# Peer retrieval as one program over 16 token tiles, with ScalarE making three of a tile's four wide one-hots

## The chip, the cores and the metric

The kernel runs on one core of a Trainium2 chip. The metric is the device time in microseconds, the median of several runs. The core's engines run side by side, each in the order of its own program, and wait for each other through semaphores: TensorE (PE in the rows, PEld for its weight loads) multiplies matrices into eight banks of PSUM; VectorE (DVE), ScalarE (ACT) and GpSimd (POOL) do elementwise work; SyncE (SP) starts transfers.

## The reference

Six layers add to a residual `x` of 4 x 512 x 256. The change touches only the last, the peer retrieval:

```python
xn = _rmsnorm(x, norm_w)
q = (xn @ w_q.T).reshape(b, t, H, 2, DK)
sim1 = jnp.einsum('bthd,hkd->bthk', q[..., 0, :], keys[:, :, 0, :])
sim2 = jnp.einsum('bthd,hkd->bthk', q[..., 1, :], keys[:, :, 1, :])
s1, i1 = jax.lax.top_k(sim1, K)
s2, i2 = jax.lax.top_k(sim2, K)
all_idx = (i1[..., :, None] * NKEYS + i2[..., None, :]).reshape(b, t, H, K * K)
all_sc = (s1[..., :, None] + s2[..., None, :]).reshape(b, t, H, K * K)
fs, pk = jax.lax.top_k(all_sc, K)
fi = jnp.take_along_axis(all_idx, pk, axis=-1)
wd = expert_down[fi]
wu = expert_up[fi]
hidden = jax.nn.gelu(jnp.einsum('btd,bthkd->bthk', xn, wd), approximate=False)
hidden = hidden * jax.nn.relu(fs)
return jnp.einsum('bthk,bthkd->btd', hidden, wu)
```

Its input is the layer norm of `x`. There are 8 heads, 64 keys of each of two kinds, so 4096 experts; each token picks 8 per head, 64 places in all.

## The kernel before

The 2048 tokens are 16 tiles of 128, four to a block (one sequence of the batch). Nothing is gathered. For each tile the kernel multiplies with all 4096 experts and weighs the result with a matrix that is zero outside the chosen 64 places of a token.

`peer_stage` first folds the query weights and the keys into `w_sim` (L2435, L2444). Then `peer_block(new, old)` makes the lists of the four tiles of block `new` and does the expert work of block `old`. It is called with (0, none), in a hardware loop with (b, b - 1) for b = 1 to 3, and with (none, 3). Each call ends in a barrier of all engines.

Lists of a tile: TensorE's similarities (L2514) are copied by ScalarE (L2581) into `sims`. VectorE's `make_lists` picks the 8 best of each head and kind (MAX8, FIND_INDEX8), their 64 sums, the 8 best sums, the two keys of each (`pick`, three operations for each kind), and writes three rows of 64 values for a token into `twice` (L2680): the place inside an expert tile, the tile, and the weight. TensorE turns them (L2526), ScalarE stores them (L2568) in `turned`. At the end of a block GpSimd copies them to `turned_old` and splits the weights into three bf16 parts, `w_parts`.

Expert work of a tile: eight down steps (L2478; two banks of PSUM take turns, so step m waits for gelu m - 2), each with a gelu by ScalarE into `act_h` (L2560). The weights come in four rounds of 16 tokens in each half of the partitions. In a round VectorE makes a narrow one-hot of the expert tile, `hot_tile` (L2690, 128x512), and a wide one of the place, `hot_part` (L2693, 128x2048); GpSimd multiplies the narrow one with the three weight parts, `hot_w` (L2607, three operations); TensorE forms the outer products (L2493, 96 matmuls); VectorE weighs `act_h` with them (L2705, two operations). Each of these buffers has two slots, by round. After four rounds the up product (L2505, 32 matmuls) sums over the experts and VectorE adds it to `x_res` (L2711).

Order on TensorE, with a block ahead: the outer products of a round of tile q, then two down steps of tile q + 1. All four tiles' similarities stand in the rounds of the block's first tile. On VectorE the whole of `make_lists(q)` stands behind the four rounds of tile q. ScalarE's work there is gelus and copies alone.

## Time and profile before

| | us |
|---|---|
| median of 3 runs | 3109.64 |
| lowest and highest | 3105.54 and 3119.89 |
| the profiled execution | 3115.9 |
| its span | 3114.1 |
| TensorE matmul busy | 2478.7 (80%) |
| VectorE busy | 1779.8 (57%) |
| ScalarE busy | 942.3 (30%) |
| GpSimd busy | 1163.7 (37%) |
| mean granted TensorE clock | 0.907 |

The busy shares are means over six layers. The stage of the change runs from 2296 us to 3105 us of the span, and the 2 MB of the result are stored behind it. In the rows a time stands first, from the span's start, then a duration, the engine, the line of the kernel, the operation, the tile written and the tiles read, the shapes and the count; brackets give idle time of the engine before the row and what ended it. TensorE's matmul of f32 shows as two records for each instruction.

### The profile page before, as it was taken

The numbers are of one execution on the slowest core, as the hardware profiler recorded it, in microseconds if no ns is written. First come the engines' busy times: TensorE is split into PE (matmuls) and PEld (weight loads), VectorE is DVE, ScalarE is ACT, GpSimd is POOL, SyncE is SP. The second block draws the span as 40 slices with busy tenths as digits, with TensorE's granted clock in tenths as the row PEclk, the third lists the DMA queues.
The fourth block names the chain that finished last, engine by engine and source line by source line (L and its number), as shares of the span: only waits on it lengthen the run. The fifth ranks groups of instructions, "written<-read, shape, count | busy, mean of one in ns | idle before, by whom it ended". The sixth has DMA issues, their size and how long they took to land. (4 is left out here: it accounts for less than half of the span.)

```text
span 3114.1 us, 54954 instructions
## 1 busy us (share of the span) xinstructions
PE 2478.7 (80%) x21854; PEld 1922.4 (62%) x21854; DVE 1779.8 (57%) x4141; ACT 942.3 (30%) x1781; POOL 1163.7 (37%) x827
## 2 busy tenths in 40 slices
PE   4798888858882679897478889599973978979796
PEld 2566666646662667786435556366652877868696
DVE  2668686744535824432246766323228796968854
ACT  2665647303431022221135545222211202111010
POOL 0678787950000045443252330000001544544453
PEclk9999999989995899998779999799976989989898
DMA  2000101021001079999731110512000000000000
GB/s 95 23 28 28 42 14 55 1 72 43 1 2 41 1 267 326 310 332 230 236 98 36 52 42 2 196 45 78 7 1 1 2 2 2 2 2 2 2 2 29
DMA packets 100601, 214.14 MB, mean 69 GB/s; under 512 B 14708, under 2 KB 55928, under 8 KB 97912
## 3 DMA queue, kind: packets, MB, share of 16 engines
q1 hardware_dynamic: 78776, 151.95, 14.0%
q0 software_dynamic: 16528, 53.17, 6.1%
q10 hardware_dynamic: 5040, 5.47, 0.5%
q8 instruction: 177, 2.90, 0.4%
q14 instruction: 80, 0.66, 0.1%
HBM read 181.01 MB, written 29.53 MB: 68 GB/s over the span
## 5 line engine op out<-in xcount | busy, mean ns | idle before, releaser
L2607 POOL TENSOR_TENSOR pr_hot_w<-pr_hot_tile,pr_w_parts 128x512 bf16<-128x512 bf16 x192 | 324.5, 1715 | 259.8 <-DVE pr_hot_tile L2690 259.8
L541 DVE TENSOR_TENSOR_SCAN ssm_h<-ssm_dA,ps 128x1024 f32<-128x1024 f32 x128 | 290.8, 2279 | 143.0 <-PE ps L247 122.2
L516 POOL TENSOR_TENSOR ssm_h<-ssm_h,ssm_c_all 128x1024 f32<-128x1024 f32 x128 | 309.8, 2420 | 155.0 <-DVE ssm_h L541 154.8
L2154 POOL DMA_INDIRECT moe_xg<-x_rows_scratch,moe_token_row x192 | 187.6, 977 | 324.6 <-PE ps L2170 187.1
L247 PEld LDWEIGHTS ps<-ssm_diag_b,ssm_uT 128*128 128x128 f32 x2048 | 252.4, 195 | 57.2 <-issue 44.0
L2478 PE MATMUL ps<-pr_xT_old,pr_down 128*128 128x128 f32 x2048 | 251.3, 284 | 26.8 <-issue 17.3
L2478 PEld LDWEIGHTS ps<-pr_xT_old,pr_down 128*128 128x128 f32 x2048 | 244.5, 199 | 34.6 <-issue 33.6
L247 PE MATMUL ps<-ssm_diag_b,ssm_uT 128*128 128x128 f32 x2048 | 255.5, 279 | 9.7 <-DVE ssm_h L541 9.7
L2186 PE MATMUL ps<-moe_xgT,moe_weights 128*128 128x128 f32 x1536 | 200.2, 286 | 61.5 <-DMA moe_weights<-L_ffn_experts_dram 53.5
L2505 PE MATMUL ps<-pr_up,pr_act_h 128*128 128x256 f32 x1024 | 233.5, 390 | 9.4 <-DVE pr_act_h L2705 9.4
L2186 PEld LDWEIGHTS ps<-moe_xgT,moe_weights 128*128 128x128 f32 x1536 | 187.0, 199 | 73.0 <-issue 43.5
L2505 PEld LDWEIGHTS ps<-pr_up,pr_act_h 128*128 128x128 f32 x1024 | 199.5, 196 | 38.2 <-DVE pr_act_h L2705 9.8
L2705 DVE TENSOR_TENSOR pr_act_h<-pr_act_h,ps 128x512 f32<-128x512 f32 x128 | 149.0, 1210 | 109.6 <-PE ps L2493 109.5
L383 ACT ACTIVATE ssm_dA<-ssm_dt,ssm_a_neg 128x511 f32<-128x511 f32 x256 | 169.4, 712 | 136.5 <-DVE ssm_h L541 136.4
L258 PE MATMUL ps<-ssm_h,ident 128*128 128x512 f32 x256 | 141.6, 637 | 65.8 <-POOL ssm_h L522 65.8
L1370 POOL DMA_INDIRECT sa_back<-y_rows_scratch,slot_row x128 | 127.6, 997 | 162.8 <-DVE x_res L1387 91.6
L2299 DVE TENSOR_TENSOR moe_hid<-moe_gate,ps 128x256 f32<-128x256 f32 x96 | 40.4, 421 | 257.6 <-ACT moe_gate L2251 255.8
L2560 ACT ACTIVATE pr_act_h<-ps 128x512 f32<-128x512 f32 x128 | 76.5, 597 | 332.3 <-PE ps L2478 332.3
L522 POOL TENSOR_TENSOR ssm_h<-ssm_h 128x512 f32<-128x512 f32 x128 | 172.9, 1351 | 0.0
L2693 DVE TENSOR_TENSOR pr_hot_part<-pr_iota,pr_turned_old 128x2048 bf16<-128x2048 f32 x64 | 146.9, 2295 | 0.0
L1314 ACT ACTIVATE sa_probs<-sa_probs,sa_top 128x128 f32<-128x128 f32 (+3 forms) x256 | 128.6, 552 | 50.5 <-DVE sa_top L1432 50.4
L1201 PE MATMUL ps<-ident,sa_probs 128*128 128x128 f32 x640 | 111.1, 295 | 33.5 <-DVE sa_pT L1442 20.3
(335 smaller groups left out, 4426.8 us busy)
## 6 DMA issues: line engine op xcount, KB each, us to landing
moe_weights<-L_ffn_experts_dram SPq DMA_DIRECT2D x192, 384.0 KB, 5.9
y_rows_scratch<-moe_y SPq DMA_DIRECT2D x96, 256.0 KB, 6.3
ssm_c_all<-xdbl_scratch SPq DMA_DIRECT2D x16, 1024.0 KB, 4.7
ga_cT<-ctx_T_dram SPq DMA_DIRECT2D x4, 1601.0 KB, 6.4
ca_cT<-ctx_T_dram SPq DMA_DIRECT2D x4, 1601.0 KB
ca_cN<-ctx_dram SPq DMA_DIRECT2D x4, 1536.0 KB
sa_flipped<-rel_rows_scratch SPq DMA_DIRECT2D x1, 4096.0 KB, 17.0
pr_down<-L_ffn_down_T_dram POOLq DMA_DIRECT2D x1, 4096.0 KB, 24.0
```

Source lines behind the costliest of these rows:

```text
L247: last = pe.matmul(ps[:, HS * (s % 2) + i, q * P:(q + 1) * P], uT[:, d, q, :], diag_b[:, HS * part + i, q, :], start=True, stop=True)
L383: last = act.activation(dA[:, s % RING, i, 1:T], dt[:, b % 2, d, 1:T], ACT.Exp, scale=a_neg[:, d, HS * part + i:HS * part + i + 1])
L516: pool.tensor_tensor(hs, hs, c_all[:, HS * part:HS * (part + 1), :], ALU.mult)\
L522: pool.tensor_tensor(h[:, s % RING, 0, :], h[:, s % RING, 0, :], h[:, s % RING, 1, :], ALU.add)\
L541: dve.tensor_tensor_scan(h[:, s % RING, :, :].rearrange("p s t -> p (s t)"), dA[:, s % RING, :, :].rearrange("p s t -> p (s t)"), ps[:, HS ...
L2154: pool.indirect_dma_start(xg[:, i % RX, :], None, x_rows[:, :], bass.IndirectOffsetOnAxis(ap=token_row[:, i:i + 1], axis=0))\
L2186: last = pe.matmul(ps[:, 2 + u % 2, n * P:(n + 1) * P], weights[:, (2 * u + a) % RW, (m * KC + c) * FF:(m * KC + c + 1) * FF], xgT[:, u % ...
L2478: last = pe.matmul(ps[:, 2 + n % 2, i * P:(i + 1) * P], down[:, c, ED * n + i, :], xT_old[:, c, q * P:(q + 1) * P], start=(c == 0), stop=( ...
L2505: last = pe.matmul(ps[:, 1, (q % 2) * D:(q % 2 + 1) * D], act_h[:, q % 2, i, :], up[:, i, :], start=(i == 0), stop=(i == ET - 1))
L2607: last = pool.tensor_tensor(hot_w[:, r % 2, part, :, :], hot_tile[:, r % 2, :, :], w_parts[:, part, q, c * CG:(c + 1) * CG].unsqueeze(2) . ...
L2693: dve.tensor_tensor(hot_part[:, r % 2, :, :], iota[:, :].unsqueeze(1).broadcast_to([P, CG, P]), turned_old[:, 0, q, cols].unsqueeze(2).bro ...
L2705: dve.tensor_tensor(hs, hs, ps[:, weight_bank(r, a), :].rearrange("p (t i) -> p t i", i=ET), ALU.mult).then_inc(sem("weighted"), 1)
```

## The change

`peer_block` and the loop are gone. One program runs over tiles t = -3 to 15, all unrolled. In iteration t an engine does, round by round (n = 0 to 3): the expert rounds of tile t; turning and storing the lists of tile t + 1 and its down steps; the list work of tile t + 2 on VectorE, cut into `largest`, `largest_sums`, `find_keys`, `write_lists`, one behind each round; the similarities of tile t + 3 in round 3. Once in four tiles the next block is normalised (`variances`, `mean_squares`, `rescale` on VectorE, `root` on GpSimd, during iterations 0, 4, 8) and turned (`turn_x`, `copy_xT`, during iterations 1, 5, 9). The copies `xT_old` and `turned_old` are replaced by second slots. `w_sim` is made in the same program. `ACT_ROUNDS = (1, 2, 3)` names the rounds whose wide one-hot ScalarE makes: 16 activations of Abs(c - i), then one Relu(1 - d) over all 2048 columns.

The core of the diff:

```diff
+ACT_ROUNDS = (1, 2, 3)
...
+                for t, live, t1, t2, t3 in tiles():
+                    for n in range(RN):
+                        if live:
+                            outer(t * RN + n)
+                        if n == 0 and t1 is not None:
+                            turn_lists(t1)
+                        if n in (1, 2) and begins(t) is not None:
+                            turn_x(begins(t), n - 1)
+                        if n == 3 and t3 is not None:
+                            similarities(t3)
+                        if t1 is not None:
+                            down_products(t1, range(n * STEPS, (n + 1) * STEPS))
+                    if live:
+                        up_products(t)
...
+                def store_turned(t):
+                    act.wait_ge(sem("lists_turned"), t + 1)
...
+                def part_one_hot(r):
+
+                    t, n = divmod(r, RN)
+                    act.wait_ge(sem("turned_stored"), 2 * (t + 1))
+                    if r >= 2:
+                        act.wait_ge(sem("outer_ready"), r - 1)
+                    for i in range(CG):
+                        c = n * CG + i
+                        last = act.activation(hot_part[:, r % 2, i, :], iota[:, :], ACT.Abs, scale=-1.0,
+                                              bias=turned[:, t % 2, 0, c:c + 1])
+                    last.then_inc(sem("part_distances"), 1)
+                    act.wait_ge(sem("part_distances"), act_rounds(r))
+                    hot = hot_part[:, r % 2, :, :]
+                    act.activation(hot, hot, ACT.Relu, scale=-1.0, bias=1.0).then_inc(sem("hot_part_act"), 1)
...
+                for t, live, t1, t2, t3 in tiles():
+                    for n in range(RN):
+                        if n == 0 and t1 is not None:
+                            store_turned(t1)
+                        if n in (1, 2) and begins(t) is not None:
+                            copy_xT(begins(t), n - 1)
+                        if live and n + 1 in ACT_ROUNDS:
+                            part_one_hot(t * RN + n + 1)
+                        if n == 3 and t3 is not None:
+                            store_sims(t3)
+                        if t1 is not None:
+                            gelu(t1, range(n * STEPS, (n + 1) * STEPS))
...
+                for t, live, t1, t2, t3 in tiles():
+                    for n in range(RN):
+                        if live:
+                            tile_weights(t * RN + n)
+                        if n == 1 and t1 is not None:
+                            split_weights(t1)
+                        if begins(t + 1) is not None and t >= 0:
+                            if n == 0:
+                                root(rstd, "var_ready", "rstd_ready", (t + 1 + LEAD) // QT)
+                            if n == 1:
+                                root(ssq, "ssq_ready", "rms_ready", (t + 1 + LEAD) // QT)
...
+                for t, live, t1, t2, t3 in tiles():
+                    for n in range(RN):
+                        r = t * RN + n
+                        if -1 <= r and r + 1 < NT * RN:
+                            one_hot(r + 1)
+                        if live:
+                            weigh(r)
+                        if n == 0 and t > 0:
+                            add_x(t - 1)
+                        if t2 is not None:
+                            (largest, largest_sums, find_keys, write_lists)[n](t2)
+                        if begins(t + 1) is not None and t >= 0 and n < 3:
+                            (variances, mean_squares, rescale)[n]((t + 1 + LEAD) // QT)
```

ScalarE before, in the loop body: gelus (L2560), copies of similarities (L2581) and the turned lists (L2568).

```order
L2560 ACTIVATE pr_act_h<-ps 128x512 x2
L2581 ACTIVATE pr_sims<-ps 128x512 x2
L2560 ACTIVATE pr_act_h<-ps 128x512 x4
L2568 ACTIVATE pr_turned<-ps 64x3x64 x2
L2560 ACTIVATE pr_act_h<-ps 128x512 x8
```

ScalarE after, one iteration with neither a block's norm nor its turn; L2580 stores the turned lists, L2608 and L2613 are the one-hot, L2567 the gelus, L2596 the similarities.

```order
L2580 ACTIVATE pr_turned<-ps 64x192 x2
L2608 ACTIVATE pr_hot_part<-pr_iota,pr_turned 128x128 x16
L2613 ACTIVATE pr_hot_part<-pr_hot_part 128x2048
L2567 ACTIVATE pr_act_h<-ps 128x512 x2
L2608 ACTIVATE pr_hot_part<-pr_iota,pr_turned 128x128 x16
L2613 ACTIVATE pr_hot_part<-pr_hot_part 128x2048
L2567 ACTIVATE pr_act_h<-ps 128x512 x2
L2608 ACTIVATE pr_hot_part<-pr_iota,pr_turned 128x128 x16
L2613 ACTIVATE pr_hot_part<-pr_hot_part 128x2048
L2567 ACTIVATE pr_act_h<-ps 128x512 x2
L2596 ACTIVATE pr_sims<-ps 128x512 x2
L2567 ACTIVATE pr_act_h<-ps 128x512 x2
```

Three one-hots now stand between the gelus, and the store of the turned lists stands ahead of the first.

TensorE after, the same iteration; L2483 are the outer products, L2533 the turned lists, L2465 the down steps, L2524 the similarities, L2494 the up product.

```order
L2483 MATMUL ps<-pr_hot_w,pr_hot_part 128x32 x96
L2533 MATMUL ps<-ident,pr_twice 128x128 x3
L2465 MATMUL ps<-pr_xT,pr_down 128x128 x16
L2483 MATMUL ps<-pr_hot_w,pr_hot_part 128x32 x96
L2465 MATMUL ps<-pr_xT,pr_down 128x128 x16
L2483 MATMUL ps<-pr_hot_w,pr_hot_part 128x32 x96
L2465 MATMUL ps<-pr_xT,pr_down 128x128 x16
L2483 MATMUL ps<-pr_hot_w,pr_hot_part 128x32 x96
L2524 MATMUL ps<-pr_w_sim,pr_xT 128x512 x4
L2465 MATMUL ps<-pr_xT,pr_down 128x128 x16
L2494 MATMUL ps<-pr_up,pr_act_h 128x256 x32
```

The lists are turned in round 0 instead of round 1, and one tile's similarities stand in round 3 of every tile instead of four tiles' in the first.

GpSimd before (L143 and L2597 are the two roots of a block, L2607 the products of all 16 rounds):

```order
L143 TENSOR_TENSOR pr_rstd<-pr_rstd,neg_half 128x4
L2597 TENSOR_TENSOR pr_ssq<-pr_ssq,neg_half 128x4
L2607 TENSOR_TENSOR pr_hot_w<-pr_hot_tile,pr_w_parts 128x512 x48
```

GpSimd after, in iterations 0, 4 and 8 (L2664 are the roots, L2644 the products of one round, L2656 to L2659 the split of the weights):

```order
L2644 TENSOR_TENSOR pr_hot_w<-pr_hot_tile,pr_w_parts 128x512 x3
L2664 TENSOR_TENSOR pr_rstd<-pr_rstd,neg_half 128x4
L2644 TENSOR_TENSOR pr_hot_w<-pr_hot_tile,pr_w_parts 128x512 x3
L2656 CAST pr_w_parts<-pr_turned 128x64
L2657 TENSOR_TENSOR pr_w_rest<-pr_turned,pr_w_parts 128x64
L2658 CAST pr_w_parts<-pr_w_rest 128x64
L2659 TENSOR_TENSOR pr_w_parts<-pr_w_rest,pr_w_parts 128x64
L2664 TENSOR_TENSOR pr_ssq<-pr_ssq,neg_half 128x4
```

The roots have moved from ahead of all products to behind those of round 0 and of round 1.

## Rows read from the trace of the kernel before

**Rows 1.** Stretches: length, each engine's busy us (instructions), granted clock, DMA.
```profile
core 0: us, PE busy (x) PEld busy (x) DVE busy (x) ACT busy (x) POOL busy (x), PEclk, DMA share, GB/s
2296.06:2396.54 100.48, 36.92 (x117) 23.72 (x117) 65.79 (x378) 10.94 (x23) 5.74 (x8) 0.58 0.00 0
2396.54:2581.62 185.08, 158.67 (x2356) 140.23 (x2356) 152.56 (x449) 30.04 (x52) 86.87 (x56) 0.91 0.01 2
```

**Rows 2.** Order of time, TensorE and ScalarE, tiles 0 and 1: start, duration.
```profile
2440.46 1.36 PE L2493 MATMUL ps<-pr_hot_w,pr_hot_part 64*128 64x32 bf16 x96
2441.76 3.70 PE L2514 MATMUL ps<-pr_w_sim,pr_xT 128*128 128x512 f32 x8
2445.29 3.73 PE L2478 MATMUL ps<-pr_xT_old,pr_down 128*128 128x128 f32 x32
2448.86 13.98 PE L2505 MATMUL ps<-pr_up,pr_act_h 128*128 128x256 f32 x64
...
2469.14 0.55 PE L2526 MATMUL ps<-ident,pr_twice 128*128 128x128 f32 x3
...
2469.72 0.68 ACT L2568 ACTIVATE pr_turned<-ps 64x192 f32<-64x192 f32 x2 [1.18 <-PE ps L2526]
```

**Rows 3.** Groups by shape, ScalarE, whole span: busy us, mean ns, idle before.
```profile
L449 ACT ACTIVATE ssm_diag_b<-ident,ssm_bT 128x128 f32<-128x128 f32 x256 | 77.7, 388 | 0.0
L2560 ACT ACTIVATE pr_act_h<-ps 128x512 f32<-128x512 f32 x128 | 76.5, 597 | 332.3 <-PE ps L2478 332.3
...
L1323 ACT ACTIVATE sa_pT<-ps 128x128 f32<-128x128 f32 x32 | 8.6, 267 | 18.3 <-PE ps L1201 18.1
...
L410 ACT ACTIVATE ssm_sz<-ssm_sz 128x2048 f32<-128x2048 f32 x4 | 7.6, 1892 | 0.0
```

**Rows 4.** Order of time, ScalarE in the first stage.
```profile
208.32 2.43 ACT L449 ACTIVATE ssm_diag_b<-ident,ssm_bT 128x128 f32<-128x128 f32 x8
```

**Rows 5.** Order of time, VectorE and GpSimd, one round of tile 1.
```profile
2459.30 0.68 DVE L2690 TENSOR_TENSOR pr_hot_tile<-pr_iota,pr_turned_old 128x512 bf16<-128x512 f32 x1
2459.90 2.29 DVE L2693 TENSOR_TENSOR pr_hot_part<-pr_iota,pr_turned_old 128x2048 bf16<-128x2048 f32 x1
...
2460.07 3.02 POOL L2607 TENSOR_TENSOR pr_hot_w<-pr_hot_tile,pr_w_parts 128x512 bf16<-128x512 bf16 x1 [18.70 <-DVE pr_hot_tile L2690]
...
2463.05 1.03 POOL L2607 TENSOR_TENSOR pr_hot_w<-pr_hot_tile,pr_w_parts 128x512 bf16<-128x512 bf16 x1
...
2464.25 2.36 DVE L2705 TENSOR_TENSOR pr_act_h<-pr_act_h,ps 128x512 f32<-128x512 f32 x2 [2.06 <-PE ps L2493]
```

**Rows 6.** Order of time, VectorE, the list work of one tile, where its parts begin.
```profile
2444.09 2.12 DVE L2639 MAX8 pr_s<-pr_sims 128x8 f32<-128x64 f32 x16
...
2449.48 0.23 DVE L2645 CAST pr_i8f<-pr_i 128x128 f32<-128x128 uint32 x1
...
2453.77 0.69 DVE L2662 TENSOR_TENSOR pr_sums<-pr_abf,pr_iota 128x512 f32<-128x512 f32 x1
...
2458.11 0.20 DVE L2671 TENSOR_SCALAR pr_lists<-pr_f 128x64 f32<-128x64 f32 x1
```

**Rows 7.** Order of time, VectorE, the norm of block 0; its waits are GpSimd's roots.
```profile
2311.26 1.41 DVE L118 BATCH_NORM_STATS2 pr_stats<-x_res 128x6 f32<-128x256 f32 x4 [17.16 <-PEq L75]
...
2314.40 1.38 DVE L126 TENSOR_SCALAR pr_sims<-x_res,pr_mv,pr_rstd 128x256 f32<-128x256 f32 x4 [1.12 <-POOL pr_rstd L143]
...
2318.98 1.67 DVE L2456 SCALAR_TENSOR_TENSOR pr_sims<-pr_sims,pr_ssq,pr_norm_w 128x256 f32<-128x256 f32 x4 [1.12 <-POOL pr_ssq L2597]
```

**Rows 8.** Order of time: first matmuls, first outer products, last sum of the stage.
```profile
2296.06 13.88 PE L2435 MATMUL ps<-pr_keys,pr_w_q 128*128 128x64 f32 x64 [2.43 <-PEq L75]
...
2414.96 1.36 PE L2493 MATMUL ps<-pr_hot_w,pr_hot_part 64*128 64x32 bf16 x96 [1.18 <-ACT pr_xT L164]
...
3104.98 0.42 DVE L2711 TENSOR_TENSOR x_res<-x_res,ps 128x256 f32<-128x256 f32 x1 [16.53 <-PE ps L2505]
```

**Rows 9.** Order of time, TensorE, a wait and what follows it.
```profile
2504.36 1.37 PE L2493 MATMUL ps<-pr_hot_w,pr_hot_part 64*128 64x32 bf16 x96 [1.82 <-issue]
...
2506.04 5.37 PE L2478 MATMUL ps<-pr_xT_old,pr_down 128*128 128x128 f32 x32
```

More of the change, by code:

```diff
@@ L2386, in peer_stage @@
     ps, sem = core.ps, core.sem
+    x = core.x
     with ExitStack() as ctx:
@@ L2432, in _, with down_products @@
             def _(pe):
+                def down_products(t, steps):
+                    for n in steps:
+                        m = t * NDOWN + n
+                        if m >= 2:
+                            pe.wait_ge(sem("gelu_done"), m - 1)
+                        for i in range(ED):
+                            for c in range(KC):
+                                last = pe.matmul(ps[:, 2 + n % 2, i * P:(i + 1) * P], down[:, c, ED * n + i, :],
+                                                 xT[:, (t // QT) % 2, c, (t % QT) * P:(t % QT + 1) * P],
+                                                 start=(c == 0), stop=(c == KC - 1))
+                        last.then_inc(sem("down_ready"), 1)
@@ new lines, in outer @@
+                def outer(r):
+                    if r % RN in ACT_ROUNDS:
+                        pe.wait_ge(sem("hot_part_act"), act_rounds(r))
+                    else:
+                        pe.wait_ge(sem("hot_part_dve"), dve_rounds(r))
+                    pe.wait_ge(sem("hot_w_ready"), r + 1)
+                    if r >= 2:
+                        pe.wait_ge(sem("weighted"), 2 * (r - 1))
+                    for i in range(CG):
+                        for part in range(PARTS):
+                            for a in range(2):
+                                s = slice(NK * a, NK * (a + 1))
+                                last = pe.matmul(ps[:, weight_bank(r, a), i * ET:(i + 1) * ET],
+                                                 hot_part[s, r % 2, i, :], hot_w[s, r % 2, part, i, :],
+                                                 start=(part == 0), stop=(part == PARTS - 1))
+                    last.then_inc(sem("outer_ready"), 1)
@@ new lines, in up_products @@
+                def up_products(t):
+                    pe.wait_ge(sem("weighted"), 2 * RN * (t + 1))
+                    if t >= 1:
+                        pe.wait_ge(sem("x_added"), t)
+                    pe.wait_ge(sem("sims_stored"), 2 * min(t + LEAD + 1, NT))
+                    for i in range(ET):
+                        last = pe.matmul(ps[:, 1, 0:D], act_h[:, t % 2, i, :], up[:, i, :],
+                                         start=(i == 0), stop=(i == ET - 1))
+                    last.then_inc(sem("up_ready"), 1)
@@ new lines, in similarities @@
+                def similarities(t):
+                    pe.wait_ge(sem("xT_ready"), KC * (t // QT + 1))
+                    if t >= LEAD:
+                        pe.wait_ge(sem("turned_stored"), 2 * (t - LEAD + 2) if t - LEAD + 1 < NT else 2 * NT)
+                    elif t:
+                        pe.wait_ge(sem("sims_stored"), 2 * t)
+                        pe.wait_ge(sem("turned_stored"), 2 * max(t - 1, 0))
+                    if t > LEAD:
+                        pe.wait_ge(sem("x_added"), t - LEAD)
+                    for a in range(2):
+                        for c in range(KC):
+                            last = pe.matmul(ps[:, a, :], xT[:, (t // QT) % 2, c, (t % QT) * P:(t % QT + 1) * P],
+                                             w_sim[:, c, a * BANK:(a + 1) * BANK],
+                                             start=(c == 0), stop=(c == KC - 1))
+                        last.then_inc(sem("sims_ready"), 1)
```

493 lines of the change are left out of this document (221 added, 272 removed).

## The prediction

> **What bounds the kernel now.** I read three views in this order: busy time by stretch, the order of time on each engine inside a tile, and the durations by shape. The change touches only the last stage, which runs from 2296 us to 3105 us. Its stretches [rows 1] are a start with almost no matmul work (100.5 us, TensorE 37 us busy), three loop bodies of four tiles (the first 185.1 us), and a last body. So a tile costs 46.3 us in the loop. TensorE's own work in a tile comes from one tile's rows [rows 2]: a round is an outer product of one-hots (1.3 us from start to start) and two steps of the down product (3.6 us from start to start, 3.73 by its own row; I take 3.7); once a tile come the similarities (3.53 us), the turned lists (0.4 us) and the up product (13.9 us). Four rounds and these make 37.8 us; the missing 8.5 us a tile are waits and block edges. VectorE carries 152.6 us of a loop body of 185.1 [rows 1], and its list work stands undivided between two tiles (15.2 us from 2444.09 to 2459.30) [rows 5, 6], so the next one-hots come late. ScalarE is busy for only 30 us of the body.
>
> **What the change removes.** First, the start. Before, lists of four tiles are made before the first outer product at 2414.96 [rows 8]; now of one. I rebuild it from rows. The folded weights end at 2310.6 as before (start 2296.06 [rows 8], 13.9 us of matmul, a copy of 0.6), and the norm now lies beside them. Two turns of x (1.0 us each at the lower clock, twice what a turn costs in rows 2) with a copy of 0.6 behind each take until 2314.1; the similarities take twice their 3.5 us at the lower clock, with the last copy 7.3 (2321.4), the list of tile 0 15.2 us (2336.7), its turn 0.5 us until the next matmul. Eight down steps with a cold start (16.2 us: from 2396.54 to 2414.96 [rows 1, 8], less 2.2 for turning x and its copies) and one tile's similarities (3.5) end at 2357. VectorE's first one-hot and GpSimd's product are ready at 2356.8. So the first outer product starts at 2357, 58 us sooner. Block ends and loop edges go too, but I don't credit them by themselves: I build the rest from tiles.
>
> Second, VectorE loses three of a tile's four wide one-hots, 2.29 us each [rows 5]. Third, the list work is cut into four pieces, one behind each round: 5.4, 4.3, 4.3 and 1.2 us [rows 6].
>
> **What it adds on ScalarE.** One wide one-hot is now 16 activations of 128x128 with a pointer operand, then a wait, then one of 128x2048. The nearest rows are the diagonals of the first stage: 0.39 us each, and eight of them in 2.43 us, so 0.29 us from start to start [rows 3, 4]. Sixteen take 15 x 0.29 + 0.39 = 4.8 us. The wide one takes 1.89 us [rows 3]. Together 6.7 us, against 2.29 on VectorE. Bounds: without the pointer's cost (0.267 us for a 128x128 from PSUM [rows 3], 0.12 less) it would be 4.8 us; with 0.1 us more for each wait, 6.9. I take 6.7, since the diagonals are the same shape with the same kind of operand.
>
> A rule of the Trainium skill speaks against this part: ScalarE: Activation LUTs, Rules for kernel authors, sends relu, add and the like to VectorE. The two durations above agree with it. By that rule the change pays only while ScalarE's time is free.
>
> **Is it free?** By sum, yes: 3 x 6.7 + 8 x 0.5 + copies, about 26 us of a tile. By order, no. ScalarE is strictly in order. In a tile it has: store the turned list of the next tile, one-hot of round 1, two gelus, one-hot of round 2, two gelus, one-hot of round 3, two gelus, two copies of similarities, two gelus. The first item waits for a turn that TensorE does only behind the tile's first outer product. So ScalarE sleeps through the up product and then stands in TensorE's way. Walk, with 0 at the start of the tile's first outer product:
> ScalarE stores the turned list from 1.9 to 2.5 (the turn ends at 1.85, the copy's row takes 0.68 [rows 2]); one-hot 1 until 9.2; two gelus until 10.1 [rows 3]; one-hot 2 until 16.8; two gelus until 17.8; one-hot 3 until 24.4. TensorE has two down steps until 5.4, waits, outer product 1 at 9.3, down steps until 14.4, waits, outer product 2 at 16.9, down steps until 22, waits, outer product 3 at 24.5. Then it is free: 1.3 + 3.5 + 3.6 + 13.9 = 22.3, so the period is 46.9 us. TensorE stands still for 3.9 + 2.5 + 2.5 = 9 us.
>
> VectorE and GpSimd don't bind there. VectorE: weighing (2.2) and x until 4.0, first list piece until 9.4, tile one-hot 2, weighing of round 1 until 13.0, second piece 17.3, weighing of round 2 at 18.3 to 20.6, third piece 24.9, one-hots of the next tile 27.8, weighing of round 3 until 30.0; the up product could start at 33.0. GpSimd's three products take 5.03 us beside VectorE's wide one-hot but the first alone takes 3.02 of these, another 1.03 [rows 5]: without the wide one-hot I take 3 x 1.03 = 3.1.
> SBUF — State Buffer of the Trainium skill (the part on the port pair that VectorE and GpSimd share) says that a VectorE instruction with two SBUF inputs locks out a GpSimd instruction that reads SBUF. The trace agrees, since the first product ends 1 us behind the wide one-hot. By this rule GpSimd's three products shrink to about 3 us in rounds 1 to 3; without it they stay at 5 and the tiles of the next paragraph cost some 4 us more.
>
> **Tiles 0, 4, 8** also normalise the next block. GpSimd's root of the variances stands between the products of rounds 0 and 1, and waits for VectorE's statistics (2.0 us [rows 7]), which stand behind the first list piece: ready at 11.4, root 1.0 us, product 1 until 15.6, outer product 1 at 15.7 instead of 9.3. VectorE then weighs round 1 (until 19.4), second piece (23.7), mean squares (3.5 us [rows 7], 27.1); GpSimd's second root waits for that (28.2) and product 2 ends at 31.3. Outer product 2 at 31.4, down steps to 36.5, outer product 3, similarities and down steps to 45. VectorE: weighing 35, third piece 39.4, rescale 1.7 [rows 7], one-hots 44.1, weighing 46.3; up product until 60.3. That is 13.4 us over a normal tile. **Tiles 1, 5, 9** turn the normalised x between outer product and one-hot, twice 1.6 us: 3.1.
>
> **Clock.** Behind a stall of 1.82 us the 32 down matmuls took 5.37 us [rows 9] instead of 3.73 [rows 2], at the lower of the two clocks. Behind the waits of rounds 1 and 2 such a loss hides under ScalarE; behind the one of round 3 it doesn't: 0 to 1.6 us a tile, I take 1.2, and 1.6 more in tiles 0, 4, 8, whose waits are 10 us.
>
> **Sum.** Thirteen normal tiles 610; tile 13 without similarities 44 (VectorE ends last), tile 14 43.4; tile 15 has no down steps, its one-hots 2 and 3 end at 8.1 and 14.8, outer product 3 and weighing at 18.7, then the last up product and its wait of 16.5 us [rows 8], so 35.3; three times 13.4 + 1.6 = 45; 9; clock 15 x 1.2 = 18. From first outer product to the last sum 805 us. Now that is 2414.96 to 3105.4, 690 us. So +115 there, -58 at the start: +57. The profiled execution, 3115.9 us with a span of 3114.1, would become 3173 and 3171; it stands 6 us over the median 3109.6, so the median becomes 3166.
>
> **Rivals.**
> (a) *TensorE bound.* ScalarE's work hides and nothing else waits: sixteen times the outer and up products (19.1), fifteen times down steps and turned lists (15.4), thirteen similarities and the turns of x make 586 us, the waits of the last tile 17, so 603 instead of 805: 2964 us. For it: 26 us of work against 38 a tile. Against: the order above; it needs a one-hot below 3.9 us. Chance 0.03.
> (b) *The other side: a cheap one-hot on ScalarE.* If its 128-wide activations run without the pointer's cost, 4.8 us instead of 6.7, each of 45 gives back 1.9: -86, so 3080 us. The forecast turns at 57 / 45 = 1.27 us, a one-hot of 5.4 us. Against it: 0.39 us in 256 diagonals. Chance 0.08.
> (c) *Only the normal tiles cost.* GpSimd's roots don't hold the products (45 less) and the clock stays high (18 less): 3103 us. Against: GpSimd is in order and the root stands ahead. Chance 0.09, with partly cheaper one-hots in it.
> (d) *More stalls than I walked*, of 2 us a tile, in VectorE's pieces behind GpSimd's products (each can hold a narrow one-hot back by 1.03 us) or at the lower clock: 3200 us. Chance 0.10.
> The forecast holds 0.70, between 3138 (no clock loss, roots 10 cheaper) and 3190 (0.1 us more for each wait, full clock loss).
>
> **Numbers.** About 0.5% (16 us) is what a measurement of this kernel can tell from no change. Faster is (a), (b) and a part of (c): 0.12. Same, 3094 to 3125: 0.09. Slower: 0.79. The range of 8 in 10 reaches from 3122 to 3200.
>
> **What would show it.** After: the first outer product near 2357; a tile of 47 to 49 us from outer product to outer product; three gaps on TensorE in each tile, released by ScalarE's one-hot; 16 activations in about 4.8 us; tiles 0, 4, 8 above 60 us with gaps released by GpSimd; VectorE with idle time in every tile. If the 16 take under 3.5 us, or the gaps in TensorE are missing, the forecast is wrong.

## The result, and the profile after

| kernel | median of its runs, us | ratio to the kernel before [95%] | stage in its profile, us |
|---|---|---|---|
| before | 3109.36 (3105.54 to 3119.89) | | 809.3 |
| changed | 3167.61 (3165.38 to 3177.95) | 1.0186 [1.0158, 1.0215] | 854.7 |

The change makes the kernel 58 us slower. "Stage" runs from the first matmul of the retrieval to the end of its last sum. Stretches of the profile after: what lies ahead of the stage, the stage, its start up to the first outer product, and tiles 0 to 3 (length, each engine's busy us with instructions, granted clock, DMA).

```profile
core 0: us, PE busy (x) PEld busy (x) DVE busy (x) ACT busy (x) POOL busy (x), PEclk, DMA share, GB/s
0.00:2302.78 2302.78, 1834.62 (x12367) 1357.31 (x12367) 1171.60 (x2358) 825.80 (x1574) 816.02 (x603) 0.91 0.28 91
2302.78:3157.45 854.67, 673.14 (x9488) 594.02 (x9488) 506.00 (x1736) 425.01 (x1021) 253.75 (x264) 0.89 0.01 2
2302.78:2362.63 59.85, 45.19 (x227) 36.34 (x228) 41.11 (x204) 13.49 (x23) 8.11 (x9) 0.73 0.00 1
2362.63:2569.82 207.19, 163.65 (x2356) 145.18 (x2356) 126.92 (x435) 105.69 (x255) 63.47 (x66) 0.91 0.01 2
```

And of the kernel before, ahead of the stage and in it:

```profile
0.00:2296.06 2296.06, 1825.28 (x12366) 1348.24 (x12367) 1168.25 (x2357) 825.76 (x1574) 816.48 (x603) 0.92 0.28 92
2296.06:3105.40 809.34, 653.42 (x9488) 574.14 (x9488) 611.53 (x1784) 116.53 (x207) 347.26 (x224) 0.88 0.01 2
```

Against [rows 8] the start is 59 us shorter, and against [rows 1] four tiles cost 207 us instead of 185. VectorE has 106 us less work in the stage, ScalarE 308 us more, and the stage is 45 us longer. The other 6.7 us between the two profiles lie ahead of it, in the same code, with TensorE 9.3 us longer busy on the same work.

The tile shows where the 45 us come from. TensorE, tile 2, in order of time (the rows that answer to [rows 2]):

```profile
2475.02 1.36 PE L2483 MATMUL ps<-pr_hot_w,pr_hot_part 64*128 64x32 bf16 x96
2476.32 0.55 PE L2533 MATMUL ps<-ident,pr_twice 128*128 128x128 f32 x3
2476.70 3.74 PE L2465 MATMUL ps<-pr_xT,pr_down 128*128 128x128 f32 x32
2484.38 1.38 PE L2483 MATMUL ps<-pr_hot_w,pr_hot_part 64*128 64x32 bf16 x96 [3.95 <-ACT pr_hot_part L2613]
2485.69 5.40 PE L2465 MATMUL ps<-pr_xT,pr_down 128*128 128x128 f32 x32
2492.10 1.36 PE L2483 MATMUL ps<-pr_hot_w,pr_hot_part 64*128 64x32 bf16 x96 [1.01 <-ACT pr_hot_part L2613]
...
2499.68 1.47 PE L2483 MATMUL ps<-pr_hot_w,pr_hot_part 64*128 64x32 bf16 x96 [2.45 <-ACT pr_hot_part L2613]
2501.07 4.46 PE L2524 MATMUL ps<-pr_w_sim,pr_xT 128*128 128x512 f32 x8
...
2508.95 13.98 PE L2494 MATMUL ps<-pr_up,pr_act_h 128*128 128x256 f32 x64
```

ScalarE in the same tile, up to the second one-hot:

```profile
2476.90 0.68 ACT L2580 ACTIVATE pr_turned<-ps 64x192 f32<-64x192 f32 x2 [14.99 <-PE ps L2533]
2477.60 4.79 ACT L2608 ACTIVATE pr_hot_part<-pr_iota,pr_turned 128x128 bf16<-128x128 f32 x16
2482.42 1.91 ACT L2613 ACTIVATE pr_hot_part<-pr_hot_part 128x2048 bf16<-128x2048 bf16 x1
2484.35 1.08 ACT L2567 ACTIVATE pr_act_h<-ps 128x512 f32<-128x512 f32 x2
2485.33 4.77 ACT L2608 ACTIVATE pr_hot_part<-pr_iota,pr_turned 128x128 bf16<-128x128 f32 x16
```

Read the two together. ScalarE sleeps 14.99 us through the up product, until the turned lists are there, and then three one-hots stand in a row with only two gelus between. TensorE's three gaps in the tile each end with one of them. The middle gap is the shortest, as the down steps ahead of it took 5.40 us: the granted clock over them was 0.69, against 1.00 over those of 3.74 us. The seven tiles with neither norm nor turn of x take 46.96 to 48.2 us. Tiles 0, 4 and 8 take 61.4, 61.1 and 61.7; TensorE in tile 0:

```profile
2362.63 1.37 PE L2483 MATMUL ps<-pr_hot_w,pr_hot_part 64*128 64x32 bf16 x96 [0.25 <-POOL pr_hot_w L2644]
...
2378.43 1.47 PE L2483 MATMUL ps<-pr_hot_w,pr_hot_part 64*128 64x32 bf16 x96 [10.38 <-POOL pr_hot_w L2644]
...
2394.50 1.47 PE L2483 MATMUL ps<-pr_hot_w,pr_hot_part 64*128 64x32 bf16 x96 [9.25 <-issue]
2395.89 5.90 PE L2465 MATMUL ps<-pr_xT,pr_down 128*128 128x128 f32 x32
```

and GpSimd there, whose root of 1.42 us waits for VectorE's variances, with the products of the next round behind it:

```profile
2373.86 1.42 POOL L2664 TENSOR_TENSOR pr_rstd<-pr_rstd,neg_half 128x4 f32<-128x4 f32 x1 [11.37 <-DVE pr_rstd L2776]
2375.25 3.04 POOL L2644 TENSOR_TENSOR pr_hot_w<-pr_hot_tile,pr_w_parts 128x512 bf16<-128x512 bf16 x3
```

The waits of the stage, added up by what ended them, with their count and the longest:

```profile
PE ps L2483 <- ACT pr_hot_part L2613: 98.5, 37, 4.8
PE ps L2483 <- issue: 48.7, 5, 10.7
PE ps L2483 <- POOL pr_hot_w L2644: 16.6, 3, 10.4
```

So the outer products wait 164 us in all. The "issue" ones end with a product of GpSimd as well: the wait of 9.25 us above ends at 2394.50, just behind the products that follow GpSimd's second root (from 2391.36).

### The profile page after: what moved, and what is told of

It is laid out like the page before. It is cut to its first block and busy times, and to the rows that moved or that the text cites. A ratio compares the mean times of both kernels' runs of the same rounds, so it can differ in the third digit from the quotient of the medians.

```text
span 3166.2 us, 55785 instructions
## 1 busy us (share of the span) xinstructions
PE 2507.8 (79%) x21854; PEld 1951.3 (62%) x21854; DVE 1677.6 (53%) x4093; ACT 1250.8 (40%) x2595; POOL 1069.8 (34%) x867
## 5 line engine op out<-in xcount | busy, mean ns | idle before, releaser
L2644 POOL TENSOR_TENSOR pr_hot_w<-pr_hot_tile,pr_w_parts 128x512 bf16<-128x512 bf16 x192 | 226.1, 1206 | 271.9 <-issue 210.1
L247 PEld LDWEIGHTS ps<-ssm_diag_b,ssm_uT 128*128 128x128 f32 x2048 | 258.5, 199 | 59.8 <-issue 44.1
L2465 PE MATMUL ps<-pr_xT,pr_down 128*128 128x128 f32 x2048 | 274.4, 299 | 0.0
L2465 PEld LDWEIGHTS ps<-pr_xT,pr_down 128*128 128x128 f32 x2048 | 268.1, 214 | 7.6 <-issue 6.7
L2608 ACT ACTIVATE pr_hot_part<-pr_iota,pr_turned 128x128 bf16<-128x128 f32 x768 | 229.3, 390 | 8.3 <-PE ps L2483 8.0
L2494 PE MATMUL ps<-pr_up,pr_act_h 128*128 128x256 f32 x1024 | 225.3, 381 | 2.8 <-DVE pr_act_h L2762 2.7
L2483 PE MATMUL ps<-pr_hot_w,pr_hot_part 64*128 64x32 bf16 x6144 | 89.3, 177 | 163.9 <-ACT pr_hot_part L2613 98.5
L2494 PEld LDWEIGHTS ps<-pr_up,pr_act_h 128*128 128x128 f32 x1024 | 194.3, 191 | 29.2 <-DVE pr_act_h L2762 3.2
L2483 PEld LDWEIGHTS ps<-pr_hot_w,pr_hot_part 64*128 64x128 bf16 x6144 | 83.1, 95 | 177.3 <-ACT pr_hot_part L2613 111.5
L2299 DVE TENSOR_TENSOR moe_hid<-moe_gate,ps 128x256 f32<-128x256 f32 x96 | 40.4, 421 | 260.1 <-ACT moe_gate L2251 259.6
```

Source lines behind the costliest of these rows:

```text
L247: last = pe.matmul(ps[:, HS * (s % 2) + i, q * P:(q + 1) * P], uT[:, d, q, :], diag_b[:, HS * part + i, q, :], start=True, stop=True)
L2465: last = pe.matmul(ps[:, 2 + n % 2, i * P:(i + 1) * P], down[:, c, ED * n + i, :], xT[:, (t // QT) % 2, c, (t % QT) * P:(t % QT + 1) * P], ...
L2483: last = pe.matmul(ps[:, weight_bank(r, a), i * ET:(i + 1) * ET], hot_part[s, r % 2, i, :], hot_w[s, r % 2, part, i, :], start=(part == 0) ...
L2494: last = pe.matmul(ps[:, 1, 0:D], act_h[:, t % 2, i, :], up[:, i, :], start=(i == 0), stop=(i == ET - 1))
L2608: last = act.activation(hot_part[:, r % 2, i, :], iota[:, :], ACT.Abs, scale=-1.0, bias=turned[:, t % 2, 0, c:c + 1])
L2644: last = pool.tensor_tensor(hot_w[:, r % 2, part, :, :], hot_tile[:, r % 2, :, :], w_parts[:, t % 2, part, c * CG:(c + 1) * CG].unsqueeze( ...
```

## The experiments

All times are medians; each ratio is to the kernel before on the same chip.

### Which half costs?

**The new program without ScalarE's part.**

```diff
-ACT_ROUNDS = (1, 2, 3)
+ACT_ROUNDS = ()
```

> The changed kernel with ACT_ROUNDS empty: the program over 16 tiles stays, VectorE makes all four wide one-hots of a tile again. My theory: the order of VectorE's pieces alone costs as much as ScalarE's chain. Walk of a normal tile with a wide one-hot of 2.29 us in each round and GpSimd's three products at 5 us: first list piece until 9.4, one-hots of round 2 until 12.3, weighing of round 1 14.5, second piece 18.8, one-hots 21.7, weighing 23.9, third piece 28.2, one-hots 31.1, weighing of round 3 33.3, so the up product at 33.4 and a period of 47 us; tiles 0, 4, 8 near 64 us. Whole: 3160 to 3180 us, no gain from taking ScalarE out. Rival, ScalarE's one-hots are the whole cost and the program over tiles is sound: a tile of 38 to 40 us, 3010 to 3050 us.

Measured: 3167.37 us, ratio 1.0190 [1.0164, 1.0216]; normal tiles 48.6 to 49.4 us. Taking ScalarE's one-hots out gains nothing, but it also gives VectorE three wide one-hots of 2.29 us a tile, so the run is not the changed kernel with ScalarE's cost alone removed. VectorE takes the place of ScalarE: outer product 1 of tile 2 comes without a wait, and outer product 2 waits for GpSimd's products, and these for the narrow one-hot, which stands behind the first piece of list work. VectorE, where that piece ends and the one-hots follow:

```profile
2473.72 2.13 DVE L2688 MAX8 pr_s<-pr_sims 128x8 f32<-128x64 f32 x16
...
2479.13 0.69 DVE L2746 TENSOR_TENSOR pr_hot_tile<-pr_iota,pr_turned 128x512 bf16<-128x512 f32 x1
2479.74 2.29 DVE L2750 TENSOR_TENSOR pr_hot_part<-pr_iota,pr_turned 128x2048 bf16<-128x2048 f32 x1
```

GpSimd and TensorE of the same kernel:

```profile
2479.95 4.97 POOL L2644 TENSOR_TENSOR pr_hot_w<-pr_hot_tile,pr_w_parts 128x512 bf16<-128x512 bf16 x3 [6.37 <-issue]
```

```profile
2485.03 1.46 PE L2483 MATMUL ps<-pr_hot_w,pr_hot_part 64*128 64x32 bf16 x96 [4.89 <-issue]
```

**ScalarE's part without the new program**, in the kernel before:

```diff
+                        if r % RN in ACT_ROUNDS:
+                            pe.wait_ge(sem("hot_part_act"), act_rounds(r))
+                        else:
+                            pe.wait_ge(sem("hot_part_ready"), r + 1 - act_rounds(r))
...
                                 store_turned(q - 1)
+                            if old is not None and n + 1 in ACT_ROUNDS:
+                                part_one_hot(q * RN + n + 1)
```

> The kernel before, with only the second part of the change: ScalarE makes the wide one-hots of rounds 1 to 3, ahead of the round's gelus; program, loop and blocks stay. My theory: in the tiles where TensorE had no wait (34.6 us) it now waits for the one-hots of rounds 2 and 3: outer product 3 at 20.7 to 22 instead of 15.6, so 5 to 6 us more in two tiles of a block, 11 in the first, nothing in the fourth: 20 us a loop body, 15 in the last block, 3175 to 3195 us. Rival, relief of VectorE (6.9 us a tile, 152.6 of 185.1 us busy in a body) shortens it: 3070 to 3090 us.

Measured: 3202.82 us, ratio 1.0314 [1.0281, 1.0347]. The direction was right; the median is 8 us above the range. Most of the miss lies in the first tile of a block, which grew from 47.82 to 63.96 us where I had put 11. So the program alone costs 61 us, the one-hots alone 98, and both together 58. That the two don't add up fits delays of VectorE and ScalarE that lie beside each other; the runs at the end of this part test it inside the new program.

**The changed kernel once more.**

> The changed kernel itself, once more on this chip, beside the three above: 3160 to 3175 us and a ratio of 1.018 to 1.020 against the kernel before. Its profile is for the stages ahead of the retrieval, which are the same code in all kernels: if the start of the retrieval lies 5 us or more from the 2302.78 us of the first profile, the difference that the first pair of profiles shows ahead of the retrieval is variation between executions and not the change. Otherwise the change does something to the earlier stages.

Measured: 3167.80 us, ratio 1.0186 [1.0167, 1.0205], stage 857.2 us from 2302.82. The start agrees with the first profile, so by the criterion set in the expectation the change would have a part in the earlier stages. I don't take that as shown: over all fourteen profiles the stage starts between 2280.05 and 2305.18 us, and kernels with this same program start it at 2284.8, 2292.5 and 2295.0. It stays open. So each median below can hold some microseconds from ahead of the stage, and where it matters I give the stage of the profile beside it.

### Is it the length of the one-hot, or its place?

**Length.**

```diff
-                    for i in range(CG):
-                        c = n * CG + i
-                        last = act.activation(hot_part[:, r % 2, i, :], iota[:, :], ACT.Abs, scale=-1.0,
-                                              bias=turned[:, t % 2, 0, c:c + 1])
+                    c = n * CG
+                    last = act.activation(hot_part[:, r % 2, :, :], iota[:, :].unsqueeze(1).broadcast_to([P, CG, P]),
+                                          ACT.Abs, scale=-1.0, bias=turned[:, t % 2, 0, c:c + 1])
```

> ScalarE's 16 activations of a one-hot replaced by one of 128x2048 with the same kind of operand (it uses one token's place for all 16 of a round, so the result is left wrong; all else stays). A one-hot on ScalarE falls from 6.7 to 3.9 us. My theory: ScalarE's chain binds in the changed kernel and VectorE's is next: outer product 3 comes at 21.1 by the narrow one-hot and GpSimd, weighing of round 3 ends at 28.9, period 42.8 instead of 47.7, whole 3095 to 3115 us. Rival, only ScalarE binds: 38 to 39 us a tile, 3030 to 3050 us. Rival, ScalarE isn't what TensorE waits for: 3160 to 3170 us.

Measured: 3110.36 us, ratio 1.0021 [1.0003, 1.0038]; normal tiles 43.8 to 45.7 us. ScalarE's one-hot is 3.9 us here:

```profile
2501.47 2.00 ACT L2607 ACTIVATE pr_hot_part<-pr_iota,pr_turned 128x2048 bf16<-128x2048 f32 x1
2503.50 1.91 ACT L2612 ACTIVATE pr_hot_part<-pr_hot_part 128x2048 bf16<-128x2048 bf16 x1
```

It is 2.8 us shorter, 45 times over, which would be 126 us if nothing else were late. Only 57 came (46 in the stage, 809.1 us). The kernel leaves out 15 of the 16 tokens' places in each of these one-hots, so its result is not the reference's; its time stands for a cheap one-hot. What ends the waits instead:

```profile
PE ps L2483 <- issue: 83.9, 24, 10.7
PE ps L2483 <- ACT pr_hot_part L2612: 18.1, 15, 1.4
```

GpSimd's products, behind VectorE's list work, are the next wait: in tile 2 (from 2448.37) VectorE's narrow one-hots start at 2457.87 and 2465.88, each right behind a piece of list work, and outer products 2 and 3 wait 1.75 and 1.82 us.

**Place of the first one-hot.** It goes ahead of the store of the turned lists, into the up product.

```diff
                     for n in range(RN):
+                        if n == 0 and live and 1 in ACT_ROUNDS:
+                            part_one_hot(t * RN + 1)
                         if n == 0 and t1 is not None:
...
-                        if live and n + 1 in ACT_ROUNDS:
+                        if n and live and n + 1 in ACT_ROUNDS:
                             part_one_hot(t * RN + n + 1)
```

> One swap on ScalarE: the one-hot of round 1 stands ahead of the store of the next tile's turned lists. The work is the same. My theory (the order, not the sum): the one-hot of round 1 now runs during the up product, outer product 1 comes at 5.2 instead of 9.3, one-hot 2 until 12.8, one-hot 3 until 20.5, period 42.9 instead of 47.7 in the 12 tiles that aren't 0, 4, 8: 3105 to 3120 us. Rival, ScalarE's sum of work (26 us of a tile) is what costs: no change, 3160 to 3170 us.

Measured: 3126.65 us, ratio 1.0064 [1.0038, 1.0089]; normal tiles 43.9 to 44.7 us where 42.9 was expected. The first gap is gone and two thirds of the loss with it (in the stage, 819.0 us, 36 of 45), with one change of order on ScalarE. TensorE in tile 3:

```profile
2502.85 1.36 PE L2483 MATMUL ps<-pr_hot_w,pr_hot_part 64*128 64x32 bf16 x96
...
2511.02 1.40 PE L2483 MATMUL ps<-pr_hot_w,pr_hot_part 64*128 64x32 bf16 x96 [3.04 <-ACT pr_hot_part L2613]
```

The median is 7 us above the range. The one-hot of round 2 now holds its outer product by 3.04 us, and at the end of tile 2 the up product waited 0.74 us for VectorE's weighing; the rest of the miss I didn't take apart.

### Tiles 0, 4 and 8

```diff
                         if begins(t + 1) is not None and t >= 0:
-                            if n == 0:
-                                root(rstd, "var_ready", "rstd_ready", (t + 1 + LEAD) // QT)
                             if n == 1:
+                                root(rstd, "var_ready", "rstd_ready", (t + 1 + LEAD) // QT)
+                            if n == 2:
                                 root(ssq, "ssq_ready", "rms_ready", (t + 1 + LEAD) // QT)
```

> GpSimd's two roots of a block each one round later in its program, behind the products of rounds 1 and 2. My theory: tiles 0, 4, 8 fall from 61.4 us to about 51, since only VectorE's extra 7 us is left: 3130 to 3142 us. Rival, VectorE's norm work itself makes these tiles long: 3160 to 3170 us.

Measured: 3138.46 us, ratio 1.0098 [1.0074, 1.0123]; tiles 0, 4 and 8 at 52.9, 53.2 and 53.2 us instead of 61.4, tiles 1, 5 and 9 at 52.1 instead of 51 to 52. The time is in the range, with these tiles 2 us longer than the 51 expected: the place of two GpSimd instructions of 1.4 us costs 29 us by the medians. In the profiles it is 25 us in the three tiles and 19 in the whole stage (836.1 us); the rest lies ahead of the stage, where this run doesn't show that the roots have a part.

**All three moves**: both of these, and in round 3 VectorE's weighing ahead of the next tile's one-hots.

```diff
-                        if -1 <= r and r + 1 < NT * RN:
+                        ahead = -1 <= r and r + 1 < NT * RN
+                        if ahead and n < 3:
                             one_hot(r + 1)
                         if live:
                             weigh(r)
+                        if ahead and n == 3:
+                            one_hot(r + 1)
```

> The changed kernel with three moves and no work changed: ScalarE's one-hot of round 1 ahead of the store, GpSimd's roots a round later, and VectorE's weighing of round 3 ahead of the next tile's one-hots. My theory: normal tile 42.7 (ScalarE's one-hot 3 at 20.5 binds), tiles 0, 4, 8 47 to 48 us: 3060 to 3075 us, faster than both kernels. Rival, the gains overlap (each shortens the same wait): 3100 to 3110 us.

Measured: 3088.70 us, ratio 0.9945 [0.9917, 0.9973], the first that is faster than the kernel before, but 14 us above my range. Normal tiles take 43.1 to 45.6 us, tiles 0, 4 and 8 51.7 to 53.0. The roots still wait for VectorE (the two of tile 4 for 7.65 and 7.55 us), and VectorE stands idle for 13 us beside the up product, with its longest list work right behind:

```profile
2643.08 2.35 DVE L2764 TENSOR_TENSOR pr_act_h<-pr_act_h,ps 128x512 f32<-128x512 f32 x2 [12.99 <-PE ps L2483]
...
2645.67 2.12 DVE L2690 MAX8 pr_s<-pr_sims 128x8 f32<-128x64 f32 x16
```

### VectorE's list work into the up product

The largest peers, their sums and the variances need nothing of the outer product that VectorE waits for. On top of the three moves:

```diff
+                        if n == 0 and t2 is not None:
+                            largest(t2)
+                            largest_sums(t2)
+                        if n == 0 and block is not None:
+                            variances(block)
                         if live:
                             weigh(r)
...
-                        if t2 is not None:
-                            (largest, largest_sums, find_keys, write_lists)[n](t2)
-                        if begins(t + 1) is not None and t >= 0 and n < 3:
-                            (variances, mean_squares, rescale)[n]((t + 1 + LEAD) // QT)
+                        if n > 1 and t2 is not None:
+                            (find_keys, write_lists)[n - 2](t2)
+                        if n in (1, 2) and block is not None:
+                            (mean_squares, rescale)[n - 1](block)
```

ScalarE makes rounds 1 and 3:

> The kernel of the three moves, with VectorE's work for the tile after next moved: the largest peers, their sums and the variances go ahead of the weighing of round 0, where VectorE stood idle for 12 to 13 us of the up product (it waited for the product of TensorE); the mean squares follow the weighing of round 1, the keys and the rescaling that of round 2, the lists that of round 3. ScalarE makes the one-hots of rounds 1 and 3. My theory: what held tiles 0, 4 and 8 at 52 us was GpSimd's root standing behind VectorE's variances, and what held the others at 43.7 was VectorE's list work ahead of the narrow one-hots. With both gone, a normal tile takes 40 to 41 us, tiles 0, 4 and 8 about 45, and the kernel 3000 to 3030 us. Rival: VectorE's sum of work beside GpSimd's products holds the tile at 43 or more wherever the work stands: 3060 to 3090, the same as without the move.

ScalarE makes none:

> The same order on VectorE, but ScalarE makes no one-hot of places: VectorE makes all of them, 0.69 to 1.5 us each. If the order on VectorE is what counts and not which engine makes the one-hots, the tile takes 38.5 to 40 us, as TensorE's own sum is 38.3 us a tile, and the kernel about 3000 us (2985 to 3020). Rival: with all one-hots and all weighing, VectorE is the bound again and the tile takes 42 us or more: 3050 or above.

ScalarE makes round 1 alone, `ACT_ROUNDS = (1,)`:

> The same order on VectorE, and ScalarE makes the one-hots of round 1 alone, which can lie beside the up product, where ScalarE has nothing else to do. My theory: no round waits for ScalarE, so a tile takes TensorE's 38.3 to 39.5 us and the kernel 2985 to 3010 us, the fastest of the three. Rival: ScalarE's slower one-hots are still on the path to outer product 1 (6.8 us in place of 0.7): then this one is 2 us a tile or more behind the kernel in which VectorE makes all, 3020 to 3050.

| ScalarE's rounds | median, us | ratio [95%] | stage | normal tiles | tiles 4, 8 | tiles 1, 5, 9 |
|---|---|---|---|---|---|---|
| 1, 3 | 3032.51 | 0.9758 [0.9742, 0.9775] | 724.7 | 41.1 to 41.6 | 41.3, 40.4 | 44.6, 43.8, 44.1 |
| none | 3009.53 | 0.9688 [0.9672, 0.9705] | 707.0 | 38.0 to 39.4 | 44.6, 44.6 | 42.4, 41.9, 40.5 |
| 1 | 2997.55 | 0.9637 [0.9602, 0.9671] | 689.9 | 38.0 to 38.1 | 43.3, 44.5 | 38.6, 38.6, 38.6 |

The rivals fall: no normal tile is held at 42 or 43 us by VectorE's sum of work. In the last two expectations I put VectorE's one-hot of places at 0.7 to 1.5 us; it takes 2.29 in these kernels as well (64 in 146.3 us), and both times came inside their ranges all the same.

Tile 0, which the table leaves out, still takes 52.9, 54.2 and 53.6 us: no up product lies ahead of it, so the moved list work stands in the open. In the last kernel it runs from 2364.14 to 2375.8, behind outer product 0 at 2363.10, and outer product 2 waits 8.52 us for GpSimd's products.

With rounds 1 and 3 the kernel is 2.5 us above the range, as the one-hot of round 3 still holds an outer product (38.1 us of waits in 15 places). TensorE in tile 3 of the last kernel: outer products 1 to 3 follow each other by 5.06 and 5.25 us, so that no gap is left but one of 0.2 us.

```profile
2493.22 1.37 PE L2483 MATMUL ps<-pr_hot_w,pr_hot_part 64*128 64x32 bf16 x96
...
2498.57 1.36 PE L2483 MATMUL ps<-pr_hot_w,pr_hot_part 64*128 64x32 bf16 x96
2499.86 3.84 PE L2465 MATMUL ps<-pr_xT,pr_down 128*128 128x128 f32 x32
2503.63 1.36 PE L2483 MATMUL ps<-pr_hot_w,pr_hot_part 64*128 64x32 bf16 x96
2504.93 3.84 PE L2465 MATMUL ps<-pr_xT,pr_down 128*128 128x128 f32 x32
2508.88 1.37 PE L2483 MATMUL ps<-pr_hot_w,pr_hot_part 64*128 64x32 bf16 x96
```

ScalarE makes this tile's only one-hot beside the up product ahead of it (from 2479.31 to 2493.22); its last part:

```profile
2484.80 1.91 ACT L2613 ACTIVATE pr_hot_part<-pr_hot_part 128x2048 bf16<-128x2048 bf16 x1
```

Between the last two kernels the intervals only just part (0.9671 against 0.9672), so the gain of round 1 on ScalarE is small beside the spread of the runs; in their profiles the stage is 17 us shorter. 9.1 us of it lie in tiles 1, 5 and 9; why there, I didn't take apart.

### That move alone

In the changed kernel, without the three other moves:

> The changed kernel with one thing moved: VectorE takes the largest peers, their sums and the variances ahead of the weighing of round 0, and the rest of that list work a round later. ScalarE's three one-hots, its order and GpSimd's stay as the change has them. My theory: in the normal tiles of the changed kernel the first three outer products wait 3.9, 1.0 and 2.5 us for ScalarE's one-hots, and VectorE's list work ends before these, so that the move gains a normal tile 0 to 2 us only; in tiles 0, 4 and 8 it takes the variances out of the way of GpSimd's root and gives back about 9 of 14 us. Kernel 3115 to 3145 us. Rival: the list work of VectorE is what every round waits for, and ScalarE's waits are only the last of two that end together: then the move alone gives 40 to 42 us a tile and 3030 to 3070 us.

Measured: 3142.92 us, ratio 1.0116 [1.0089, 1.0143]. Normal tiles stay at 47.9 to 48.4 us, with gaps behind ScalarE of 3.95, 0.37 and 2.45 us in tile 2, where the changed kernel has 3.95, 1.01 and 2.45; tiles 4 and 8 fall from 61 to 50, tile 0 to 58.5.

The same, and VectorE makes all one-hots:

> The same one move, and VectorE makes all four one-hots of places (as in the run that took ScalarE out of the changed kernel, which had 48 to 50 us a tile and 3167 us). My theory: the two causes of the slow tile stood side by side, ScalarE's 6.8 us one-hot and VectorE's list work ahead of each round's narrow one-hot, and each alone is enough for 47 us. With both gone the tile falls to 38.5 to 40 us with tiles 0, 4 and 8 near 47, so the kernel to 3010 to 3035 us, within 25 us of the best run, although the roots and round 3's weighing stand where the change put them. Rival: without these two other moves the rounds still wait for the weighing behind the next round's 2.29 us one-hot: 43 us a tile and 3070 to 3090.

Measured: 3027.69 us, ratio 0.9751 [0.9734, 0.9767]; normal tiles 38.95 to 39.0 us, tiles 4 and 8 at 50, tile 0 at 62. The waits of these two kernels, first with ScalarE's one-hots and then without:

```profile
PE ps L2483 <- ACT pr_hot_part L2613: 106.5, 39, 4.8
PE ps L2483 <- POOL pr_hot_w L2644: 18.1, 3, 12.0
PE ps L2483 <- issue: 15.5, 3, 5.6
```

```profile
PE ps L2483 <- issue: 30.3, 6, 8.4
PE ps L2483 <- POOL pr_hot_w L2644: 21.6, 2, 14.2
PE ps L2494 <- DVE pr_act_h L2762: 11.8, 12, 4.1
```

With the run without ScalarE's one-hots above, these make a square. As changed: 47.0 to 48.2 us a normal tile. ScalarE's one-hots out: 48.6 to 49.4. The list work moved: 47.9 to 48.4. Both: 39. So neither step alone gains anything, and the two together gain 8 to 9 us: there are two causes, and each hides the other.

They are not equal in the changed kernel itself. The step that takes ScalarE out puts three wide one-hots on VectorE, 6.9 us a tile, and only with these does VectorE's order hold a tile at 49 us. The two runs that ease ScalarE alone and leave VectorE's work as it is, the shorter one-hot and the earlier one, stand at 43.8 to 45.7 us, with some waits for ScalarE still in them. So in the changed kernel ScalarE's order sets the normal tile at 47 to 48 us, and VectorE's list order stands 2 to 4 us behind it.

## Why the prediction was right, and where it wasn't

The forecast of 3166 us, slower, stands against 3167.6. Its steps, one by one:

| step | predicted, us | measured, us |
|---|---|---|
| first outer product, from the stage's start | 60.9 | 59.85 |
| ScalarE's one-hot | 4.8 + 1.89 | 4.79 + 1.91 |
| outer products 1, 2, 3 of a normal tile, from its first | 9.3, 16.9, 24.5 | 9.36, 17.08, 24.66 |
| GpSimd's three products without the wide one-hot | 3.1 | 3.04 to 3.05 |
| seven normal tiles | 337 (48.1 each) | 333.7 |
| tiles 0, 4, 8 | 189 (63.1 each) | 184.2 |
| tiles 1, 5, 9 | 154 (51.2 each) | 154.0 |
| tiles 13, 14, 15 | 125 | 123.0 |
| first outer product to last sum | 805 | 794.8 |

**Right:** the cause that the changed kernel waits for. ScalarE has the time by its sum and not by its order, since the store of the turned lists stands ahead of the first one-hot and waits for TensorE. The run with that one move gives back 41 of 58 us, or 36 of the 45 in the stage. The roots are shown by their own run as well: outer products 1 and 2 of tile 0 came 15.8 and 31.9 us behind its first, against 15.7 and 31.4 in the walk.

**Wrong in size: the clock term.** The loss is there: behind the gap of 3.95 us the down steps took 5.40 us. I had read such a time as one at the lower clock; the granted clock was 0.69 over these steps and 0.68 over those of [rows 9], between the two levels of 1.2 and 2.4 GHz. I charged 1.2 us to every tile and 1.6 more to tiles 0, 4 and 8. In normal tiles 0.8 us came out (mean 47.67 against the 46.9 of the walk); in tile 2 it is the similarities behind the third gap, 4.46 us at a granted clock of 0.82 against 3.70 in [rows 2]. In tiles 0, 4 and 8 1.1 of the 2.8 charged came out (61.4 against the 60.3 of the walk). In tile 0 the slow matmuls of round 1 lie beside the wait of 9.25 us. Those of round 2 (5.90 us for the down steps) made TensorE 2.2 us later, and in the walk it would have stood still for 1.3 of these, for VectorE's weighing.

**Wrong: "the profiled execution ... would become 3173 ... so the median becomes 3166".** The stage grew by 45 us, not the 57 worked out. That the total fits within 2 us is luck. The stage was 12 us too dear. I took what lies ahead of it as fixed, and it was 6.7 us longer in the profile after. And I let the profiled execution stand 6 us over the median once more, where it stood 0.4 over it (3167.96 against 3167.61). The last two make up for the first: the profiled execution took 3168 us where I had 3173, the median 3168 where I had 3166.

**Wrong: the slope of the rival with a cheap one-hot.** I let every microsecond off ScalarE's one-hot count 45 times and the sign turn at a one-hot of 5.4 us. At 3.9 us the kernel was still level with the one before (1.0021). "VectorE and GpSimd don't bind there" holds only while ScalarE is late; I had walked VectorE beside a ScalarE that held it back, and never alone. With ScalarE eased, VectorE's list work ahead of the narrow one-hots holds the tile at 44 to 46 us. That is why the prediction names one cause where there are two.

**The rival of a TensorE bound** (603 us from the first outer product to the end) was no fancy: the last kernel takes 630 there. It needed another order on VectorE, and two of ScalarE's three one-hots back on VectorE, not a faster ScalarE.

## What to carry to other kernels

An engine with half of its time free is no free engine: walk its order against the engine that sets the end, and look at what its first instruction in a round waits for, since all that is queued behind waits too. When a gap has gone, walk every engine again without it, because two late engines can cover the same gap and a removal alone can then measure as nothing. Ask also where the removed work goes: here it went to the second late engine. The gain here came from the longest idle stretch of VectorE: work that needs nothing of the awaited result goes ahead of the wait.

## What the runs showed of the hardware

**VectorE and GpSimd hold each other up in both directions.** GpSimd's three products take 4.97 us beside VectorE's wide one-hot and 3.04 without it. The other way, in the kernel in which ScalarE makes round 1 alone, VectorE's narrow one-hot, 0.68 us alone, takes 1.27 where it starts in GpSimd's third product:

```profile
2459.35 0.68 DVE L2748 TENSOR_TENSOR pr_hot_tile<-pr_iota,pr_turned 128x512 bf16<-128x512 f32 x1
2459.94 2.29 DVE L2752 TENSOR_TENSOR pr_hot_part<-pr_iota,pr_turned 128x2048 bf16<-128x2048 f32 x1
...
2464.42 1.27 DVE L2748 TENSOR_TENSOR pr_hot_tile<-pr_iota,pr_turned 128x512 bf16<-128x512 f32 x1
```

```profile
2460.16 4.98 POOL L2646 TENSOR_TENSOR pr_hot_w<-pr_hot_tile,pr_w_parts 128x512 bf16<-128x512 bf16 x3 [0.96 <-POOL pr_w_parts L2661]
```

GpSimd ends at 2465.14, and the one-hot 0.55 us later. In the Trainium skill, SBUF — State Buffer (SBUF: two separate sides) says of VectorE instructions with two SBUF inputs and GpSimd instructions that read SBUF that whichever of the two starts first keeps the pair for its whole instruction; the trace agrees, with 0.6 us of it here. My sum priced only GpSimd's side; VectorE's stood in rival (d), at up to 1.03 us.

**ScalarE's activations with a pointer** run at 0.29 us from start to start also when they write bf16 (16 in 4.77 to 4.79 us, the last of them 0.39), and one over 2048 columns of f32 with a broadcast input takes 2.00 us, against 1.91 from bf16.

**The stages ahead** take 2280 to 2305 us in fourteen profiles, though their code is the same in all, with TensorE busy for 1821.6 us in one of the short ones and 1838.9 in one of the long ones. What decides it was not found. So a difference of under 25 us between two single profiles says nothing unless it is read in the stage itself.
